# Last store of the running maxima in two parts; pool weights loaded by another queue

**Profiler page.** One profiled execution on the slowest core, in us unless ns is written; L12 is line 12 of the kernel. 1 busy time (PEld: TensorE's weight loads), 2 busy tenths in 40 slices (PEclk: granted clock), 3 DMA queues, 4 the chain that ended last, 5 costly groups with the idle time before them and its releaser, 6 DMA issues. The chain is left out here.

```text
span 1044.1 us, 17374 instructions
## 1 busy us (share of the span) xinstructions
PE 739.7 (71%) x4099; PEld 494.4 (47%) x4100; DVE 677.4 (65%) x1637; ACT 488.9 (47%) x1061; POOL 607.0 (58%) x585
## 2 busy tenths in 40 slices
PE   3935444454454777767673684399999999999994
PEld 2612222232232433433342573277777777777773
DVE  4756977977887897665764567555555555555552
ACT  2524544544544655444443243445554554555452
POOL 7777777777777777777774540134444444444431
PEclk9965555555555555555555797599999999999997
DMA  7887788788888888766775696312222222222210
GB/s 246 280 290 250 249 299 315 267 286 302 273 289 295 297 319 270 242 229 222 231 232 171 221 353 219 137 32 38 33 38 42 41 43 41 41 41 41 35 15 1
DMA packets 84747, 189.65 MB, mean 182 GB/s; under 512 B 17987, under 2 KB 48154, under 8 KB 82390
## 3 DMA queue, kind: packets, MB, share of 16 engines
q1 hardware_dynamic: 50372, 115.05, 31.3%
q0 software_dynamic: 32272, 71.54, 25.6%
q10 hardware_dynamic: 2050, 2.49, 0.8%
HBM read 105.82 MB, written 85.09 MB: 183 GB/s over the span
## 5 line engine op out<-in xcount | busy, mean ns | idle before, releaser
L641 POOL DMA_INDIRECT arena<-h_rows,arena x379 | 386.6, 1020 | 115.8 <-issue 83.5
L779 ACT ACTIVATE ps<-arena 128x256 f32<-128x256 f32 x416 | 187.6, 471 | 191.5 <-DMA arena<-h_rows,arena 155.5
L1046 DVE SCALAR_TENSOR_TENSOR arena<-arena,ps 128x256 f32<-128x256 f32 x416 | 196.8, 473 | 121.2 <-ACT ps L779 114.7
L1476 POOL DMA_INDIRECT xs<-ffn_in,q_tok x56 | 58.5, 1045 | 214.5 <-ACT xs L1559 187.5
L1653 PE MATMUL ps<-arena,xs 128*128 x1344 | 157.9, 274 | 2.2 <-DVE xs L1591 2.2
L1629 PE MATMUL ps<-arena,xs 128*128 x672 | 156.7, 384 | 0.9 <-DVE xs L1572 0.9
L1653 PEld LDWEIGHTS ps<-arena,xs 128*128 128x128 f16 x1344 | 131.2, 98 | 31.9 <-issue 7.0
L1591 DVE SCALAR_TENSOR_TENSOR xs<-ps,sh,xs 128x512 f16<-128x512 f32 x112 | 78.9, 746 | 86.4 <-ACT xs L1552 86.4
L1543 ACT ACTIVATE xs<-xs 128x512 f32<-128x512 f32 x112 | 70.6, 631 | 102.7 <-DVE xs L1582 101.3
L1483 POOL DMA_INDIRECT out_dram<-xs,q_tok x56 | 88.6, 1583 | 34.7 <-ACT xs L1559 18.7
L1629 PEld LDWEIGHTS ps<-arena,xs 128*128 128x128 f16 x672 | 66.3, 99 | 69.5 <-issue 3.9
(11 more groups left out here) (260 smaller groups left out, 1092.0 us busy)
## 6 DMA issues: line engine op xcount, KB each, us to landing
running_max<-arena SPq DMA_DIRECT2D x104, 512.0 KB
arena<-in_L_ffn_W_dram SPq DMA_DIRECT2D x16, 1024.0 KB, 6.6
w_parts<-arena SPq DMA_DIRECT2D x8, 1024.0 KB, 11.0
arena<-h_rows,arena POOLq DMA_INDIRECT x379, 4.0
arena<-w_parts SPq DMA_DIRECT2D x5, 1024.0 KB, 9.1
arena<-in_L_ffn_b_dram SPq DMA_DIRECT2D x8, 512.0 KB, 6.4
early_columns<-arena SPq DMA_DIRECT2D x4, 896.0 KB, 4.8
h_rows<-arena SPq DMA_DIRECT2D x25, 128.0 KB, 3.8
```

What stands on the lines that cost most here:

```text
L641: pool.indirect_dma_start(gath[:, s, :], None, h_dram, bass.IndirectOffsetOnAxis(index, 0), bounds_check=last_h, oob_is_err=False)\
L779: act.activation(scaled(g, s), gath[:, s, :], ACT.Copy, scale=col(w_e, g * G + s)).then_inc(s_scaled, 1)
L1046: dve.scalar_tensor_tensor(out=run[:, k, s, :], in0=before, scalar=col(flag, g * G + s), in1=scaled(g, s), op0=ALU.add, op1=ALU.max).then_ ...
```

**Old kernel.**

| what | us |
| --- | --- |
| median of three runs | 1046.52 |
| the profiled execution's own time | 1045.82 |
| its span in the profile | 1044.1 |
| GpSimd busy | 607.0 (58%) |
| TensorE busy | 739.7 (71%) |
| last of 25 stores of h issued at | 55.2 |
| issue to landing of such a store (128 KB), median | 3.8 |
| last fold of the running maxima ends at | 566.80 |
| last store of maxima (512 KB) issued at | 566.9 |
| its data on the DMA engines, in slices of 0.2 us | 567.6 to 569.0 |

**Reference program.**

```python
f = layernorm(x)
h = relu(f @ W_pool.T + b_pool)
m = h[src] * edge_weight1
neigh = segment_max(m, dst, 3125)          # 0 where a node has no edge
x = x + f @ W_self.T + b_self + neigh @ W_neigh.T + b_neigh
f = layernorm(x)
w = top2 softmax of (f @ Wg + bg)
x = x + sum over e of w[:, e] * (gelu(f @ W1[e] + b1[e]) @ W2[e] + b2[e])
```

**Change tried.** SyncE loads the pool weights, after the first chunk of x; ScalarE did so before, after the source indices. The pool bias stays on ScalarE's queue, and its arrival is now counted with the second chunk of x, for which VectorE waits. TensorE waits for the weights alone. The last part of the last group's maxima, four columns, is stored as three columns, once these are folded, and then as one.

```diff
                 for c, (a, b) in enumerate(X_CHUNKS[:-1]):
                     load(xs[:, a:b, 0:D], x_v[:, a:b, :], s_x[c])
+                    if c == 0:
+                        load(w_nat, Wp.rearrange("(c p) k -> p c k", p=P), s_wp)
...
                         for part in range(PARTS):
+                            if g == GROUPS - 1 and part == PARTS - 1:
+                                sp.wait_ge(s_fold, g * G + G + G - 1)
+                                sp.dma_start(run_v[:, COLS - STEPS:COLS - 1, :], run[:, k, G - STEPS:G - 1, :])\
+                                  .then_inc(s_rst[k], 16)
                             sp.wait_ge(s_fold, g * G + G + (part + 1) * STEPS)
...
-                            sp.dma_start(run_v[:, bass.ds(g * G + part * STEPS, STEPS), :],
-                                         run[:, k, part * STEPS:(part + 1) * STEPS, :]).then_inc(s_rst[k], 16)
+                            first, steps = part * STEPS, STEPS
+                            if g == GROUPS - 1 and part == PARTS - 1:
+                                first, steps = G - 1, 1
+                            sp.dma_start(run_v[:, bass.ds(g * G + first, steps), :],
+                                         run[:, k, first:first + steps, :]).then_inc(s_rst[k], 16)
...
                 for k in range(2):
-                    sp.wait_ge(s_rst[k], 16 * PARTS * (GROUPS // 2))
+                    sp.wait_ge(s_rst[k], 16 * (PARTS * (GROUPS // 2) + k))
...
                 for k in range(2):
-                    pool.wait_ge(s_rst[k], 16 * PARTS * (GROUPS // 2))
+                    pool.wait_ge(s_rst[k], 16 * (PARTS * (GROUPS // 2) + k))
...
-                act.dma_start(w_nat, Wp.rearrange("(c p) k -> p c k", p=P)).then_inc(s_wp, 16)
-                act.dma_start(bp_b[:, :], bp.partition_broadcast(P)).then_inc(s_wp, 16)
+                act.dma_start(bp_b[:, :], bp.partition_broadcast(P)).then_inc(s_x[1], 16)
...
                 def loaded(c):
-                    dve.wait_ge(s_x[c], 16 if c < 4 else 32)
+                    dve.wait_ge(s_x[c], 32 if c in (1, 4) else 16)
...
                 taken = span(1)[1]
-                dve.wait_ge(s_wp, 32)
...
                 pe.wait_ge(s_const, 1)
-                pe.wait_ge(s_wp, 32)
+                pe.wait_ge(s_wp, 16)
```

**Predicted.** GpSimd's row gathers were taken to set the pace until the maxima are complete. From 1046.5 us, 0.4 came off for the late half and 0 for the early half: 1046.1 us, range 1044.4 to 1047.4.

**After the run.** Change in run time: -0.44%.

Seven runs of each kernel gave a median of 1041.06 us after (1038.02 to 1042.85) and 1044.94 us before (1043.10 to 1047.17): a ratio of 0.9956, with a 95% interval of 0.9938 to 0.9975, so 2.6 to 6.5 us less. Three of the seven runs before are those that the forecast started from; the other four have a median of 1044.17. The forecast of 1046.1 us, with a range of 1044.4 to 1047.4, was too high. Two things that the runs showed have to be kept apart: what the change gains for good, and what this pair of medians holds besides.

The account below looks back on a forecast made before the run.

Parts of the forecast that it names:

- The gathers set the pace: Until the maxima are complete: GpSimd's 379 row gathers, one every 1.3 us from 61.21 to 563 us, set the pace.
- The early half, "worth 0": At the start: moving the weights' load and freeing TensorE from the bias gains 0, give or take 0.5 us.
- GpSimd's start was not to move: At the first early gather: start at 8.49 us hangs on the source indices, whose place in their queue doesn't change.
- a delay was the risk: At the start: weights ahead of x delay the source indices by 0.7 us, moving every gather: 1046.8 us; slower 0.10.
- The second term: Before the first h gather: last h store, issued at 55.2 us, lands in 3.8 us, by 59, while GpSimd is busy.
- The split store's 0.3 to 0.5 us: After the last fold: smaller last store brings first-ends gather and write about 1 us earlier; 0.3 to 0.5 us remains.
- The base: Whole kernel: the time before the change, taken as 1046.5 us, from which the gains were subtracted.

Follow-up runs that it names:

- early half alone: Kernel before with only the pool weights moved behind x's first chunk, TensorE awaiting them alone, bias counted with the second chunk; store whole: 1042.73 us, ratio 0.9992.

**Why the prediction was wrong, and where it was right.**

The main cause first. What the runs showed the change to gain is GpSimd's earlier start: in the three traces with the whole early half (the whole change twice, its early half alone) the first gather of h began at 59.59, 59.61 and 60.27 us, in the two without any of it at 61.21 and 61.74. The means are 59.82 and 61.48, so 1.65 us or 0.16% of the time. The whole change measured a second time came out at a ratio of 0.9985 (0.9969 to 1.0001), which fits that figure; but this interval also holds a ratio of 1, so the gain is clear in the traces and not in these times. The 3.9 us of the first comparison did not come back: in all, 19 runs of the whole change had a median of 1041.50 us and 47 of the kernel before 1043.67. What exceeds 1.65 us has no cause in a line of the change that any run showed. So of the 5.0 us by which the forecast was too high, 1.6 are its base, 1046.52 us against the 1044.94 of the same comparison, 1.65 are the start, and 2.2 have no cause that was shown; 0.4 go off for the split store, which was forecast to gain them and did not.

**The gathers set the pace: right.** The forecast held that GpSimd's gathers of rows of h follow one another every 1.3 us. In every trace the idle time before each gather but the first is 0.30 to 0.32 us, whatever it is put down to. What GpSimd gains or loses at its first gather of h reaches the end, give or take the spread of the later stages: with the weights loaded last the gathers began 5.43 us late and the span was 4.9 us longer.

**The early half, "worth 0": wrong, in two terms.** The forecast held that loading the pool weights by the other queue and waiting for them alone would gain nothing. GpSimd's start was not to move, because the source indices keep their place in their queue, and a delay was the risk. It came earlier: GpSimd's first early gather, which waits for the indices, began at 7.65 to 7.81 us in the four traces with the weights between the first two chunks of x, and at 8.49 to 8.57 in the four without. The place in the own queue did not decide. Nor did taking the weights off that queue: with the weights on SyncE's queue behind all of x the gather began at 8.51 us. What the four early traces share is the weights between the chunks on the other queue.

The second term was the landing of the last h store: the forecast took the median of 25 stores, 3.8 us, and had it landed by 59 us, behind GpSimd's work. In the trace before, that store was issued here, and among the 25 the time from issue to landing, where the trace gives it, was (least, median, most, in us):

```profile
55.25 0.32 SPq L491 DMA_DIRECT2D h_rows<-arena  x1
...
DMA to landing us min/median/max: 1.8/3.8/5.3
```

The last one took 5.2 us, about as long as the slowest, so it landed at 60.4, and the first gather of h started 0.8 us behind that. The same 0.8 us lie between the landing of the last h store and the first gather of h in the other four traces in which TensorE began at 10.1 us or later. GpSimd idled there for 0.60 to 1.10 us instead of 0.30, and with the weights loaded last, where nothing else hides it, for 6.12. So without that last case the stores held the gather up by 0.3 to 0.8 us. With the whole early half TensorE began at 7 us, the last store was issued at 51.7 to 52.0 us, some 3 us earlier as forecast, and this wait was gone. It takes both parts: with the weights moved and both waits kept the first gather of h began at 60.69 us, with the wait changed and the weights left on ScalarE's queue at 61.38. Of the 1.62 us between the first two traces, 0.82 are the earlier indices and 0.30 this wait; the other 0.50 lie within the early gathers, which took 52.12 us before, 51.62 and 51.61 with the whole change, and 52.16 with its early half alone, so no line of the change is shown to have made them.

**The split store's 0.3 to 0.5 us: wrong, it was 0.** The forecast held that storing the last four columns of maxima as three and one brings the gather of first ends and GpSimd's write back 1 us earlier, and that 0.3 to 0.5 us of this reach the gather of neighbour maxima. The size of the step was right, as the gather of first ends came 2.51 us after the last fold instead of 3.44. But the gather of neighbour maxima waits for two things, which in the trace before were ready together: it started 0.79 us after the end indices and 3.32 us after the start of the write back. With the write back 0.9 us earlier it still started 0.79 us after the end indices, in both traces of the whole change; the forecast took 0.3 us for this, from another gather's release. In the other traces it started 3.32 to 3.34 us after the write back, and 0.79 to 1.16 us after the end indices. With the split store alone the kernel was at 1.0018 (0.9996 to 1.0039). The Trainium skill's page "DMA: Bandwidth & Descriptors" (section "Anatomy of one DMA — SWDGE (gpsimd) path", a fit for GpSimd's queue) puts a transfer at 2.0 us plus its bytes at 436 GB/s; an estimate by it is 3.2 us for 512 KB and 2.3 for 128 KB. On SyncE's queue the traces show less from issue to landing, 2.6 us for the last 512 KB (early half alone) and 1.7 for the last 128 KB (whole change, again); the difference of 0.9 us agrees. The rest of the 3.44 and 2.51 us is mostly the 0.7 us from the landing to the start of the gather.

**The base and the range: wrong.** The forecast started from 1046.52 us, a median of three runs that lay within 2 us of each other. In the 47 runs of the three comparisons the same kernel took 1038.99 to 1051.20 us, 1043.67 in the median, so the base stood 2.9 us too high, more than the 1.65 us that the change is shown to gain. The table shows where executions differ. "Weights moved, waits kept" has the pool weights between the first two chunks of x, with TensorE and VectorE waiting for weights and bias; "wait changed, queues kept" has them on ScalarE's queue, with TensorE waiting for them alone; "weights loaded last" has them on SyncE's queue behind all of x, with both waits. Each column is a stretch of that kernel's timeline: the h gathers from the start of the first to that of the last, the join from the end of the last fold of maxima to the start of the first gather of neighbour maxima, the second product from there to the start of the add of the gate's bias, and the rest from there to the end of the span. The 4 to 5 us between the last gather and the last fold are in no column.

| kernel | first h gather at | h gathers | join | second product | rest | span |
| --- | --- | --- | --- | --- | --- | --- |
| before | 61.21 | 500.86 | 10.34 | 61.21 | 405.75 | 1044.1 |
| whole change | 59.59 | 501.40 | 10.34 | 59.12 | 405.77 | 1041.1 |
| whole change, again | 59.61 | 498.90 | 10.33 | 61.84 | 405.77 | 1041.2 |
| early half alone | 60.27 | 498.57 | 10.34 | 57.65 | 405.49 | 1037.0 |
| split store alone | 61.74 | 501.55 | 10.71 | 62.21 | 403.16 | 1043.7 |
| weights moved, waits kept | 60.69 | 499.70 | 10.42 | 64.80 | 403.10 | 1043.3 |
| wait changed, queues kept | 61.38 | 501.00 | 10.37 | 60.78 | 405.90 | 1044.0 |
| weights loaded last | 66.64 | 499.81 | 10.37 | 64.43 | 403.09 | 1049.0 |

No edit touches the gathers, the second product or the rest, and still the gathers take 498.6 to 501.6 us, the second product 57.7 to 64.8, and the rest 403.1 in three traces and 405.5 to 405.9 in five. In the gathers it is the instructions themselves that differ, 384.3 to 387.4 us in sum, and not the idle time between them. The whole change differs from itself by 2.5 and 2.7 us in these two. So the 2.1 us in the second product between the first two traces are no more than the same kernel differs from itself. Why seven runs against seven lay 3.9 us apart, with an interval that ends short of the 0.9984 of the earlier start, stays open.

**What to carry to other kernels.**

Before forecasting a change of a few tenths of a per cent, get the spread of the kernel from more than three runs, and of a difference between two traces count a stage only where it holds an edited line, or where the difference comes again in a second pair. For an engine that sets the pace, check the landing of the very last transfer that it waits for, not the median, and see which other queue is busy when its first input arrives. A branch that is shortened pays nothing where another branch, here the end indices, is ready no earlier and holds the same instruction.

**What the runs showed of the hardware.**

The source indices, 182 KB and two smaller pieces at the head of ScalarE's queue, release GpSimd 0.8 us earlier when 256 KB of weights stand between the first and the second chunk of x on SyncE's queue (its first gather starts at 7.65 to 7.81 us against 8.49 to 8.57), and don't when the same weights stand behind all of x (8.51). The Trainium skill's page "DMA: Bandwidth & Descriptors" (section "Queues, rings and completion order") says that each DMA engine takes turns between the queues for which it has work, packet by packet; the traces agree in that the other queue's contents moved the start by 0.8 us, but which step of it made the 0.8 us was not tried.

The gather that waits for a store of 128 KB and one of 384 KB on the same queue started 3.70 us after the last fold where the small store was issued 0.72 us behind the large one, and 2.51 us after it where it was issued 2.17 us behind, at 565.96 after 563.79 us.

The time of a store of 128 KB from issue to landing differs by more than 3 us: 1.8 to 5.3 us among the stores of h in the trace before, and from the landing of the last to the start of the GpSimd instruction that waits for it another 0.8 us pass.
